# Decoder layer on one core: the feed-forward stage's instruction lists in a new order

## The edit

The loops over s in the feed-forward lists of TensorE, ScalarE and VectorE become explicit lists in another order. On TensorE the transposes of x and the ups stand further ahead of the down products, and the parts of a down product (down, down_low) are split by ups and transposes of other sequences. On VectorE scales_x(1) stands ahead of hidden(0), hidden(2) ahead of dequant_h(1), and the results stand at other places. On GpSimd moments3(1) stands one step earlier. down now waits for the two halves of the copied high part one after the other, and scales_h waits for hout_ready from b = 2 on. No instruction that computes is added or taken away.

```diff
--- before.py
+++ after.py
@@ -626,6 +626,8 @@
                 elif b >= 1:
                     pe.wait_ge(sem("out_ready"), min(b, B - 2))
                 for k in range(FK):
+                    if b < B - 1 and k % 4 == 0:
+                        pe.wait_ge(sem("hhi_ready"), 2 * b + k // 4 + 1)
                     mm(down_bank(b)[:, 0:C], hhi[:, u, k, :], w3s[:, k, :], start=(k == 0), stop=False)
 
             def down_low(b):
@@ -650,18 +652,72 @@
             t_xq(0)
             less_xhi(0)
             pe.wait_ge(sem("sw_ready"), 2)
-            for s in range(B + 2):
-                at_step(up, s, 0)
-                at_step(t_h, s - 2)
-                at_step(up, s, 1)
-                if s == 0:
-                    for b in range(HB, B):
-                        t_o(b)
-                at_step(t_xq, s + 1)
-                at_step(less_hhi, s - 2)
-                at_step(down, s - 2)
-                at_step(less_xhi, s + 1)
-                at_step(down_low, s - 2)
+            t_xq(1)
+            up(0, 0)
+            up(0, 1)
+            t_o(HB)
+            less_xhi(1)
+            t_o(HB + 1)
+            up(1, 0)
+            t_xq(2)
+            t_o(B - 2)
+            less_xhi(2)
+            t_o(B - 1)
+            up(1, 1)
+            up(2, 0)
+            t_xq(3)
+            less_xhi(3)
+            t_h(0)
+            up(2, 1)
+            less_hhi(0)
+            up(3, 0)
+            down(0)
+            down_low(0)
+            t_h(1)
+            up(3, 1)
+            less_hhi(1)
+            down(1)
+            t_xq(HB)
+            down_low(1)
+            less_xhi(HB)
+            t_h(2)
+            up(HB, 0)
+            t_xq(HB + 1)
+            down(2)
+            less_xhi(HB + 1)
+            up(HB, 1)
+            up(HB + 1, 0)
+            t_xq(B - 2)
+            less_hhi(2)
+            up(HB + 1, 1)
+            less_xhi(B - 2)
+            t_h(3)
+            down_low(2)
+            t_xq(B - 1)
+            less_hhi(3)
+            up(B - 2, 0)
+            up(B - 2, 1)
+            t_h(HB)
+            less_xhi(B - 1)
+            down(3)
+            less_hhi(HB)
+            down_low(3)
+            up(B - 1, 0)
+            up(B - 1, 1)
+            t_h(HB + 1)
+            down(HB)
+            less_hhi(HB + 1)
+            down_low(HB)
+            t_h(B - 2)
+            down(HB + 1)
+            down(B - 2)
+            less_hhi(B - 2)
+            down_low(HB + 1)
+            t_h(B - 1)
+            down_low(B - 2)
+            less_hhi(B - 1)
+            down(B - 1)
+            down_low(B - 1)
 
 
         @block.scalar
@@ -851,23 +907,68 @@
                 norm3(b)
             e_xq(0)
             low_x(0)
-            for s in range(B + 2):
-                at_step(silu, s)
-                at_step(e_h, s - 2, 0)
-                if s != B + 1:
-                    at_step(e_h, s - 2, 1)
-                if s > 1 and s < B - 1:
-                    at_step(round_h, s - 1)
-                at_step(e_xq, s + 1)
-                at_step(low_h, s - 2, 0)
-                if s != B + 1:
-                    at_step(low_h, s - 2, 1)
-                at_step(low_x, s + 1)
-                if s == 1:
-                    round_h(0)
-                if s in (2, 3):
-                    norm3(2 * s)
-                    norm3(2 * s + 1)
+            silu(0)
+            e_xq(1)
+            low_x(1)
+            e_xq(2)
+            silu(1)
+            low_x(2)
+            round_h(0)
+            e_xq(3)
+            silu(2)
+            e_h(0, 0)
+            e_h(0, 1)
+            norm3(HB)
+            norm3(HB + 1)
+            low_x(3)
+            round_h(1)
+            low_h(0, 0)
+            low_h(0, 1)
+            silu(3)
+            e_h(1, 0)
+            e_h(1, 1)
+            round_h(2)
+            low_h(1, 0)
+            low_h(1, 1)
+            e_xq(HB)
+            low_x(HB)
+            norm3(B - 2)
+            norm3(B - 1)
+            e_h(2, 0)
+            e_h(2, 1)
+            e_xq(HB + 1)
+            silu(HB)
+            low_x(HB + 1)
+            round_h(3)
+            low_h(2, 0)
+            low_h(2, 1)
+            e_xq(B - 2)
+            silu(HB + 1)
+            low_x(B - 2)
+            e_h(3, 0)
+            e_h(3, 1)
+            low_h(3, 0)
+            low_h(3, 1)
+            round_h(HB)
+            silu(B - 2)
+            e_xq(B - 1)
+            e_h(HB, 0)
+            e_h(HB, 1)
+            round_h(HB + 1)
+            low_x(B - 1)
+            low_h(HB, 0)
+            low_h(HB, 1)
+            silu(B - 1)
+            e_h(HB + 1, 0)
+            e_h(HB + 1, 1)
+            low_h(HB + 1, 0)
+            low_h(HB + 1, 1)
+            e_h(B - 2, 0)
+            e_h(B - 2, 1)
+            low_h(B - 2, 0)
+            low_h(B - 2, 1)
+            e_h(B - 1, 0)
+            low_h(B - 1, 0)
 
 
         @block.vector
@@ -1149,7 +1250,7 @@
                 u = b % 2
                 wait("hid_ready", b + 1)
                 scales(ham, hrc, hsc, hid, NF, "h", b, Q_EPS)
-                if b == B - 1:
+                if b >= 2:
                     wait("hout_ready", b - 1)
                 V.tensor_reduce(htop[:, u:u + 1], hsc[:, u, :], AX.X, ALU.max).then_inc(sem("htop_ready"), 1)
                 wait("h_rc", b + 1)
@@ -1213,34 +1314,47 @@
                     dequant_x(0)
             gate_and_sum(ROUNDS - 2, 1)
             gate_and_sum(ROUNDS - 1, 1)
-            for s in range(B):
-                if s < B - 1:
-                    at_step(result, s - 3)
-                if s == HB:
-                    scales_x(3)
-                    dequant_x(3)
-                at_step(hidden, s)
-                if s == 1:
-                    residual3(3)
-                if s < B - 1:
-                    at_step(dequant_h, s - 1)
-                at_step(scales_h, s)
-                if s == 0:
-                    scales_x(1)
-                    dequant_x(1)
-                    residual3(2)
-                if s == 1:
-                    moments3(1)
-                if s == 2:
-                    scales_x(2)
-                    dequant_x(2)
-                if s >= B - 2:
-                    scale_last(s)
-                if s == B - 2:
-                    result(s - 2)
-                    dequant_h(s)
+            scales_x(1)
+            hidden(0)
+            dequant_x(1)
+            scales_h(0)
+            residual3(2)
+            residual3(3)
+            moments3(1)
+            dequant_h(0)
+            hidden(1)
+            scales_h(1)
+            hidden(2)
+            scales_h(2)
+            dequant_h(1)
+            scales_x(2)
+            result(0)
+            dequant_x(2)
+            dequant_h(2)
+            hidden(3)
+            result(1)
+            scales_h(3)
+            scales_x(3)
+            dequant_x(3)
+            hidden(HB)
+            dequant_h(3)
+            scales_h(HB)
+            hidden(HB + 1)
+            result(2)
+            scales_h(HB + 1)
+            dequant_h(HB)
+            hidden(B - 2)
+            scales_h(B - 2)
+            dequant_h(HB + 1)
+            scale_last(B - 2)
+            result(3)
+            dequant_h(B - 2)
+            hidden(B - 1)
+            scales_h(B - 1)
+            result(HB)
+            scale_last(B - 1)
             dequant_h(B - 1)
-            result(B - 3)
+            result(HB + 1)
             last_high()
             result(B - 2)
             last_low()
@@ -1433,7 +1547,7 @@
                     relative_h(s)
                 else:
                     out_scale(s)
-                if s == 1:
+                if s == 0:
                     moments3(1)
```

## The computation

```python
def _quant_act(x):
    xg = x.reshape(shp[:-1] + (shp[-1] // GSIZE, GSIZE))          # GSIZE = 64
    s = jnp.clip(jnp.max(jnp.abs(xg), axis=-1, keepdims=True), EPS, None)
    q = jnp.round(jnp.clip(xg * (QB / s), -QB, QB)) * (s / QB)    # QB = 127
    return _ste(x, q.reshape(shp))
def _bitlinear(x, w):
    return _quant_act(x) @ _quant_weight_1b(w).T
h = jax.nn.silu(_bitlinear(x, w1)) * _bitlinear(x, w2)            # 256 -> 1024
return _bitlinear(h, w3)                                          # 1024 -> 256
# x = x + attn(norm(x)); x = x + conv(norm(x)); x = x + ffn(norm(x))
```

## Baseline

| what | value |
|---|---|
| device time, median of 2 runs | 215.91 us (215.44 to 216.38) |
| profiled execution, own time | 216.28 us |
| its span in the trace | 214.5 us |
| busy over the span: PE / DVE / ACT / POOL | 191.7 / 167.6 / 105.7 / 95.9 us |
| chain that ended last, by engine | PE 47%, DVE 38%, issue 7%, POOL 5%, ACT 3% |

### One profiled run, no edit

One profiled execution on the slowest core, in us unless ns is written; L12 is line 12 of the kernel. 1 busy time (PEld: TensorE's weight loads), 2 busy tenths in 40 slices (PEclk: granted clock), 3 DMA queues, 4 the chain that ended last, 5 costly groups with the idle time before them and its releaser, 6 DMA issues.

```text
span 214.5 us, 3661 instructions
## 1 busy us (share of the span) xinstructions
PE 191.7 (89%) x1241; PEld 122.4 (57%) x1249; DVE 167.6 (78%) x320; ACT 105.7 (49%) x205; POOL 95.9 (45%) x148
## 2 busy tenths in 40 slices
PE   7799989889797997999998999967877899999994
PEld 2455435435454554577876888854534556666662
DVE  0667976487858767558798999998898899786993
ACT  2278548746737354331129800305154797557551
POOL 5278215206343126355899998920323625332000
PEclk9999999999979999799999999999999999999999
DMA  6999560723806450001232331200000000000002
GB/s 204 339 414 388 164 124 5 122 52 71 127 0 122 27 98 0 5 24 50 73 98 70 104 101 61 88 24 0 0 0 3 3 24 28 24 1 24 28 0 73
DMA packets 25937, 16.95 MB, mean 79 GB/s; under 512 B 16448, under 2 KB 24768, under 8 KB 25920
## 3 DMA queue, kind: packets, MB, share of 16 engines
q1 hardware_dynamic: 25776, 16.19, 28.1%
q10 hardware_dynamic: 144, 0.53, 0.7%
HBM read 11.74 MB, written 1.05 MB: 60 GB/s over the span
## 4 chain that ended last, share of the span: by engine, by line
PE 47%; DVE 38%; issue 7%; POOL 5%; ACT 3%; DVEq 0%; POOLq 0%
DVE nmax L955 6%; DVE z L1018 4%; PE ring L589 4%; DVE oT L1021 4%; PE pq_pproj L438 4%; PE ring L466 3%; PE ring L369 3%; PE ring L367 3%; DVE ham L1132 3%; PE pq_pproj L318 3%; PE ring L459 3%; DVE pT L1145 2%; DVE kv L1180 2%; PE ring L461 2%; PE ring L460 2%
## 5 line engine op out<-in xcount | busy, mean ns | idle before, releaser
L1328 POOL TENSOR_TENSOR kv<-vT,cT 128x512 f32<-128x512 f32 x32 | 33.6, 1068 | 2.8 <-PE ring L461 2.8
L1410 POOL TENSOR_TENSOR hv<-pT,hrc 128x1024 f32<-128x1024 f32 x6 | 11.4, 1902 | 35.4 <-DVE htop L1154 35.4
L955 DVE TENSOR_REDUCE nmax<-ring 128x8 f32<-128x1024 f32 x16 | 19.5, 1220 | 7.7 <-PE ring L369 7.5
L459 PE MATMUL ring<-kv,toep 128*128 128x256 f32 x64 | 19.9, 393 | 2.7 <-DVE z L1018 1.8
L1018 DVE TENSOR_TENSOR z<-ring,cT 128x1024 f32<-128x1024 f32 (+1 forms) x17 | 19.6, 1151 | 1.0 <-PE ring L461 1.0
L1021 DVE TENSOR_REDUCE oT<-z 128x128 f32<-128x1024 f32 (+1 forms) x17 | 19.7, 1157 | 0.6
L460 PE MATMUL ring<-kv,toep 128*128 128x256 f32 x64 | 19.0, 379 | 0.0
L461 PE MATMUL ring<-kv,toep 128*128 128x256 f32 x64 | 19.0, 379 | 0.0
L731 ACT ACTIVATE pT<-ring 128x1024 f32<-128x1024 f32 x16 | 16.4, 1025 | 3.2 <-PE ring L391 3.2
L1317 POOL TENSOR_TENSOR rs<-ve,half_neg 128x1 f32<-128x1 f32 x8 | 4.9, 617 | 27.3 <-DVE ve L994 27.3
L1145 DVE SCALAR_TENSOR_TENSOR pT<-ring,sw,pT 128x1024 f32<-128x1024 f32 x8 | 10.2, 1279 | 6.1 <-PE ring L589 4.7
(11 more groups left out here) (192 smaller groups left out, 481.7 us busy)
## 6 DMA issues: line engine op xcount, KB each, us to landing
toep<-filt SPq DMA_DIRECT2D x32, 128.0 KB, 2.0
cT<-ctx_g SPq DMA_DIRECT2D x2, 512.0 KB, 7.6
w1f<-w1t SPq DMA_DIRECT2D x1, 1024.0 KB, 10.0
w2f<-w2t SPq DMA_DIRECT2D x1, 1024.0 KB, 12.1
w3f<-w3t SPq DMA_DIRECT2D x1, 1024.0 KB, 14.6
out<-res SPq DMA_DIRECT2D x8, 128.0 KB, 1.7
tab<-table ACTq DMA_DIRECT2D x1, 522.0 KB, 4.3
kv<-x_t SPq DMA_DIRECT2D x2, 256.0 KB, 5.7
```

Source lines behind the costliest of these rows:

```text
L459: mm(ring[:, slot, C:2 * C], toep[:, t % U, P:C], kvs[:, 0, :], start=True, stop=False)
L955: V.tensor_reduce(nmax[:, u, heads], ring[:, 2 * r:2 * r + 2, :].rearrange("p g (i k) -> p (g i) k", i=GRP), AX.X, ALU.max, negate=True).t ...
L1328: Q.tensor_tensor(kv[:, t % NSLOT, :, :, :], vi, cj, ALU.mult).then_inc(sem("kv_ready"), 1)
```

## A guess before measuring

No single engine bounds the feed-forward stage: TensorE and VectorE, both nearly full, take turns waiting. A best case of about 5 us less 1.5 us for stalls gives 3.5 us gained: 212.4 us, between 210.0 and 215.4.

## Timing with the edit

The edit saved 2.5% of the run time.

| executions | before | after |
|---|---|---|
| device time, median (lowest to highest) | 216.16 us (213.84 to 217.14, 10 runs) | 210.87 us (209.46 to 215.69, 11 runs) |
| ratio, 95% interval | | 0.9749 (0.9697 to 0.9802) |
| profiled execution: its time / span | 216.28 / 214.5 us | 209.59 / 207.8 us |

The account below looks back on a forecast made before the run.

Parts of the forecast that it names:

- the 2% that the forecast held likeliest: Whole kernel: time within 2% of before, chance 0.57; faster by over 2% had 0.37, slower by over 2% 0.06.
- The sum: Feed-forward stage: the end moves with the last hidden transposes (207.80); their tail to 214.50 stays about as long.
- TensorE's own bound: Last hidden transposes: about 54.6 us of TensorE work from 145.54, early 1.2 us idle, so start near 201.6.
- VectorE's bound of 202.8: Last hidden transposes: 50.6 us of VectorE work from 150.67 plus about 1.5 us of small gaps, so start near 202.8.
- The best case of about 5 us: Feed-forward stage: gain of about 5 us if the last hidden transposes start near 202.8 instead of 207.80.
- The deduction for stalls, 1.5 us: Feed-forward stage: 1.5 us left for remaining stalls, leaving 3.5 us gained.
- which stalls remain: First hidden transposes, first two sequences' low products wait for GpSimd and ScalarE; down products for results behind VectorE's scales; 1.5 us.
- The way to the other side: Strict lists: a result or copy put late stalls both engines; two stalls of 3 us more give about 218.5 us.

Follow-up runs that it names:

- The new order in the first half alone: Changed kernel's lists until sequences 0 to 3 are up and 0 and 1 down, then the old kernel's lists: stage 66.6 us.
- the new order in the second half alone: Old kernel's lists until sequences 0 to 3 are up and 0 and 1 down, then the changed kernel's lists: stage 68.7 us.

## Afterwards

### Why the prediction was right, and where it was off

**The main cause.** In the feed-forward stage TensorE had waited again and again for the copies and the values of x (4.2 us in all). With x's second scales ahead on VectorE, and x's transposes and the ups ahead on TensorE, these waits fell to 1.5 us, and the stage, from the last convolution product to the end, got 3.13 us shorter (68.96 to 65.83). The new order in the first half alone gave 2.35 us of that, with these waits at 2.0 us; the new order in the second half alone gave 0.2. VectorE's waits for the second up product of a sequence fell too, from 4.7 to 0.2 us, but they are no measure of the gain: with the first half alone 4.2 of them were still there. The early scales alone, in the kernel before, gave 1.30 us. Without them the rest of the new order was a loss: with these scales put back the stage took 73.1 us, and 69.95 when TensorE's clock was kept up. Which of the other moves of the first half, x's transposes or the ups, gave how much was not measured.

**The direction and the time.** The forecast was 212.4 us, 3.5 less than before, with a range of 210.0 to 215.4; the measured median, 210.87, lies in it. At equal granted clock the gain is 3.0 to 3.3 us, close to the 3.5. The rest of the 5.3 us between the medians comes with the levels of the clock: the changed kernel had 7 of 12 executions on the two upper levels, the kernel before 11 of 26. That part wasn't forecast, and no run shows that the new order caused it: in the profiled execution of before the drops lay ahead of the changed part, where the instructions are the same. That the median fell by more than the gain at equal clock is luck as far as is known. At equal clock the gain is 1.4 to 1.5%, inside the 2% that the forecast held likeliest; by the measured ratio, 2.5%, it is outside, though the interval (2.0 to 3.0%) doesn't settle it.

**The sum.** It said that the end moves with the last sequence's hidden transposes and that the tail stays. Right: they moved by 3.10 us (62.26 to 59.16 us behind the last convolution product), and the tail is 6.67 us for 6.70. The low down product of 0.9 us that was put behind them went into idle time of TensorE there, since the tail got no longer. TensorE's own bound is added up wrongly by 0.3 us: 145.54, 54.6 and 1.2 make 201.3 and not 201.6. VectorE's bound of 202.8 was the later one, so the forecast doesn't hang on it. TensorE's idle time ahead of them fell from 6.8 to 5.2 us; with the moved product that makes 2.5 of the 3.1 us, and busy times, whose ends are modelled, don't resolve the rest.

**The bounds.** The best case of about 5 us set all waits on VectorE to nothing but small gaps, and its work to what it had been; 3.1 of it came. The deduction for stalls, 1.5 us, was 0.4 too small. VectorE's work didn't stay: between the last convolution product and the last transposes it was busy for 54.4 us before and 56.2 after, with no instruction added.

**The step that was wrong: which stalls remain.** The forecast left 1.5 us for stalls: the first hidden transposes and low products would wait for the chain over GpSimd's scaling and ScalarE's rounding, and down products for results. Neither shows: TensorE has no wait for a result, and the only one for a low part is 0.2 us. So the right size of the deduction owes something to luck. The stalls that remain, 1.84 and 1.16 us, stand ahead of the hidden transposes of sequences 1 and 4 and have one cause: VectorE's dequantisation was started beside GpSimd's scaling of another sequence and was held until that ended. It took 2.94 and 2.69 us, where the forecast had counted VectorE's steps at their lengths of before (50.6 us in sum), 1.2 us for this one, from a trace in which it never met a scaling. But that trace did show the effect on another step: the scales' instruction xsc, on 128x8 elements, took 1.18 us beside the scaling of sequence 0, and 0.17 where no scaling ran. With the two scalings halved the dequantisations took 2.08 and 1.83 us and the stage fell by another 1.8 us, to 4.9 below the kernel before. The Trainium skill has this in the page "SBUF — State Buffer", section "SBUF: two separate sides": a VectorE instruction with two SBUF inputs and a GpSimd instruction that reads SBUF exclude each other, and whichever starts first keeps the other out for its whole length. The trace agrees, with 2.94 us for 1.2.

**The way to the other side.** Two stalls of 3 us from a step put late were the stated danger. The changed order has none, but it is close: with x's second scales late one wait of 3.9 us arose, and the stage got 7.3 us longer. Of these, 3.15 were TensorE's clock, which fell behind that wait: with the wait filled by matmuls of zeros it stayed at full speed, while x's third transposes came no earlier. The danger was real and its price higher than a stall's own length.

### What to carry to other kernels

When two engines take turns at waiting, look for the input that can be prepared earliest, and move its producer on every engine that has a part in it: here x's scales on VectorE and x's transposes and ups on TensorE. The scales alone gave 1.3 us, the rest without them was a loss of 1.0 us even at full clock, and both gave 3.1. Before forecasting a new order, ask of each GpSimd instruction which VectorE instructions it will now run beside, and price those with two SBUF inputs at their own length plus what is left of GpSimd's. Here that would have been an estimate of 3.1 and 2.8 us (1.2 and the 1.86 and 1.60 us that were left), for 2.94 and 2.69 measured. An instruction whose length differs from place to place in the trace of before is the sign to look for. Compare stages from a common point, such as the end of the last instruction that the change leaves alone; here this took 3.6 us of clock out of a difference of 6.7 between two spans.

### What the hardware showed that was not expected

- VectorE and GpSimd held each other up: a dequantisation of 1.21 us took 2.94 beside a scaling of 1.90, and 2.08 beside half of one; GpSimd's instruction of 0.19 us then took 1.17. Even an instruction with one input of 128x8 elements was held (1.18 us for 0.17), so two inputs from SBUF are not the only case. Not every one was: the maxima (one input from SBUF, 0.68 us in the changed kernel at 172.37, beside the scaling from 172.33, as elsewhere) and the hidden product (one from PSUM, one from SBUF) kept their lengths beside the scaling. After the change, on VectorE, beside the scaling from 179.98 to 181.88:

```profile
180.39 1.28 DVE L1246 SCALAR_TENSOR_TENSOR pT<-ring,sw,pT 128x1024 f32<-128x1024 f32 x1 [0.28 <-ACT pT L872]
```

- With x's second scales late, a wait of 3.9 us on TensorE was followed by a granted clock of 0.58 over the next 4.1 us, and another of 2.2 us by one of 0.66 over the 5 us that began 0.9 us after it. With the first wait filled by matmuls of zeros neither drop came, though the second wait was as long. The two drops together cost 3.15 us.
- Executions of the same kernel lay on levels 1 to 2 us apart, in the order of their mean granted clock: 212.63, 214.03 and 216.11 us at 1.00, 0.992 and 0.984 for the kernel before.
